# Layer-norm sums of two output projections run up by VectorE in PSUM instead of by TensorE for every block

**Profile.** How to read it: one execution, slowest core, us unless ns; L and a number is a source line. 1 busy time by engine, 2 the same in 40 slices (tenths; PEclk the granted TensorE clock), 3 DMA queues, 4 the chain that set the end, 5 groups by cost and what they waited for, 6 DMA issues and landing times.

```text
span 5023.8 us, 67580 instructions; the slowest of 8 cores (4989.8 to 5023.8 us)
## 1 busy us (share of the span) xinstructions
PE 4710.1 (94%) x21444; PEld 2035.4 (41%) x21444; DVE 3279.9 (65%) x4063; ACT 2808.9 (56%) x3028; POOL 198.8 (4%) x280
## 2 busy tenths in 40 slices
PE   4789999999989997799999999999999999999996
PEld 1334444444434442344444444444444444334441
DVE  2965555555531117798899899899889889941116
ACT  6323333333420002488988988988888898930000
POOL 0000000000000000100000000000001000000000
PEclk8989999999999999999999999999999999999997
DMA  8742322322294443713114041221404110264444
GB/s 227 184 85 55 63 53 44 63 53 43 47 260 73 72 72 119 145 22 54 29 26 67 16 69 21 43 41 26 67 13 72 21 29 13 78 163 81 73 74 142
DMA packets 183704, 363.88 MB, mean 72 GB/s; under 512 B 95552, under 2 KB 111296, under 8 KB 172736
## 3 DMA queue, kind: packets, MB, share of 16 engines
q0 software_dynamic: 39744, 187.78, 21.4%
q1 hardware_dynamic: 143616, 171.78, 12.4%
HBM read 477.01 MB, written 49.28 MB: 105 GB/s over the span
## 4 chain that ended last, share of the span: by engine, by line
PE 70%; DVE 11%; issue 7%; ACT 5%; DMA 5%; SPq 1%; DVEq 0%; ACTq 0%; POOLq 0%
PE PS L841 17%; PE PS L421 15%; PE PS L1154 12%; PE PS L1168 11%; PE PS L1132 7%; ACT b_p L1216 4%; DVE b_da L1253 4%; PE PS L566 2%; PE PS L549 2%; DMA xn<-xT 2%; DMA a_vg<-a_cb 1%; DVE TR L1013 1%; DVE xn L353 1%; PE PS L920 1%; DVE b_da L1313 1%
## 5 line engine op out<-in xcount | busy, mean ns | idle before, releaser
L1216 ACT ACTIVATE b_p<-PS 128x1024 bf16<-128x1024 f32 x2048 | 2053.0, 1023 | 285.9 <-PE PS L1154 195.6
L1154 PE MATMUL PS<-b_q,b_kt 128*128 128x512 bf16 x4096 | 1217.6, 379 | 47.3 <-ACT b_p L1216 44.3
L1168 PE MATMUL PS<-b_p,b_vg 128*128 128x512 bf16 x4096 | 1218.2, 379 | 0.3 <-ACT b_p L1216 0.3
L1253 DVE TENSOR_TENSOR b_da<-b_da,b_tmp 128x1024 f32<-128x1024 f32 x960 | 1169.2, 1218 | 6.6
L421 PE MATMUL PS<-xn,a_w 128*128 128x512 bf16 x4096 | 970.3, 383 | 39.5 <-DVE xn L353 27.0
L841 PE MATMUL PS<-CTX,w_wo 128*128 128x512 bf16 x4096 | 898.0, 380 | 1.4 <-ACT b_rec L1206 1.1
L1317 DVE TENSOR_TENSOR b_tmp<-b_p 128x1024 bf16<-128x1024 bf16 x960 | 661.0, 689 | 208.4 <-ACT b_p L1216 190.1
L1132 PE MATMUL PS<-xn,b_w 128*128 128x512 bf16 x2048 | 701.7, 381 | 47.2 <-DVE xn L1413 23.6
L1154 PEld LDWEIGHTS PS<-b_q,b_kt 128*128 128x128 bf16 x4096 | 369.0, 97 | 613.2 <-issue 248.9
L860 DVE TENSOR_TENSOR TR<-TR,PS 128x1024 f32<-128x1024 f32 x64 | 78.1, 1221 | 811.8 <-PE PS L841 761.9
L421 PEld LDWEIGHTS PS<-xn,a_w 128*128 128x128 bf16 x4096 | 398.5, 98 | 511.6 <-issue 78.8
(11 more groups left out here) (115 smaller groups left out, 2555.5 us busy)
## 6 DMA issues: line engine op xcount, KB each, us to landing
x_s<-xT SPq DMA_DIRECT2D x64, 512.0 KB, 5.3
a_w<-wqaR POOLq DMA_DIRECT2D x32, 1024.0 KB, 10.1
w_wo<-woaR POOLq DMA_DIRECT2D x64, 512.0 KB, 6.2
b_w<-wqbR POOLq DMA_DIRECT2D x32, 1024.0 KB, 8.7
w_wo<-wobR POOLq DMA_DIRECT2D x64, 512.0 KB, 6.2
xn<-xT SPq DMA_DIRECT2D x32, 512.0 KB, 14.8
TR<-xT SPq DMA_DIRECT2D x32, 512.0 KB, 25.4
trd<-TR SPq DMA_DIRECT2D x32, 512.0 KB, 2.7
```

The costliest lines, as they stand in the source:

```text
L1154: mm = e.matmul(SPS[s % 2][:, half_cols(i)], BKT[:, kc % RING, (2 * t + i) % 16, :], BQ[:, h % 4, half_cols(hf)], start=True, stop=True)
L1168: mm = e.matmul(CPS[u % 2], BVG[:, kc % RING, z * 128:(z + 1) * 128], BP[:, s % PRING, half_cols(i)], start=(t == 0 and i == 0), stop=(t = ...
L1216: e.activation(BP[:, s % PRING, :], SPS[s % 2], AF.Exp, bias=-CSTAB, scale=INVSQ).then_inc(b_exp, 1)
L1253: e.tensor_tensor(DA[:], DA[:], TMP[:, P % 2, :], ALU.add).then_inc(b_acc, 1)
```

**Old kernel.**

| | us |
|---|---|
| median of 3 runs | 5017.8 |
| lowest and highest run | 5016.54, 5022.2 |
| the profiled execution | 5025.35 |
| span of its slowest core (core 1) | 5023.8 |
| spans of the eight cores | 4989.8 to 5023.8 |
| TensorE busy, share of the span | 4710.1 (94%) |
| VectorE busy | 3279.9 (65%) |
| ScalarE busy | 2808.9 (56%) |
| line 841 (projection matmuls) on the chain that ended last | 17% of the span |

**Task.**

```python
x = L0_attn_a_hidden_states                       # 4 x 2048 x 4096
x = x + attn_a(layernorm(x), Wq, Wk, Wv, Wo_a)    # ends in  out @ Wo.T   (projection k = 0)
x = x + ffn(layernorm(x), A, B, Wr, br)
x = x + attn_b(layernorm(x), Wq, Wo_b, kv_cache, block_table)   # ends in  ctx @ Wo  (k = 1)
x = x + ffn(layernorm(x), A, B, Wr, br)

def layernorm(x, eps=1e-5):
    m = mean(x, axis=-1); v = var(x, axis=-1)     # over the 4096 features
    return (x - m) / sqrt(v + eps)
```

**Patch.** In each projection the first 31 blocks are no longer summed over the partitions one by one. VectorE adds each new block, in float32, to a running sum held in `SUM`, and ScalarE's squares, now float32 in the same SBUF that held the two bf16 tiles, to another in `SQS`. After the 31st block VectorE splits each of the two sums into a bf16 value and its bf16 rest; TensorE sums both parts over the partitions, four matmuls per sum, behind the first and behind the second half of the last block. The last block's own copy and squares are summed by four matmuls as before. The results lie in other PSUM regions (`SUMF`, `SQF`), which `act_stat` and `dve_stat` now read. Waits on `l_st` elsewhere only change their counts. The helper `pe_stats` stays in use in `pe_mix`.

```diff
                    ("b_cs", [128, 2, TOK], BF16)])
         MREP, RREP, BCS = T["l_m"], T["l_r"], T["b_cs"]
         WO = E(nc.sbuf_tensor("w_wo", [128, 3, 16, 128], BF16))
-        WXB = E(nc.sbuf_tensor("w_xb", [128, TOK], BF16))
-        WXQ = E(nc.sbuf_tensor("w_xq", [128, TOK], BF16))
+        WX = E(nc.sbuf_tensor("w_x", [128, 2, TOK], BF16))
+        WXB, WXQ = WX[:, 0, :], WX[:, 1, :]
+        WXF = WX[:].rearrange("p a b -> p (a b)").bitcast(F32)
         ATS = E(nc.sbuf_tensor("n_at", [128, NCHUNK, 128], BF16))
         WRS = E(nc.sbuf_tensor("n_wr", [128, NCHUNK, 8], BF16))
...
         w_mm = sem("w_mm")
         w_tr = [sem(f"w_tr{i}") for i in range(4)]
         w_add = sem("w_add")
+        w_as = sem("w_as")
+        w_aq = sem("w_aq")
+        w_hi = sem("w_hi")
+        w_lo = sem("w_lo")
         w_cp = sem("w_cp")
         w_sq = sem("w_sq")
         l_st = sem("l_st")
+        l_sp = sem("l_sp")
         l_m = sem("l_m")
         l_v = sem("l_v")
         l_l = sem("l_l")
...
         yps = [PS0[:, 0:TOK], PS0[:, TOK:SEQ]]
         SUM, SQS = PS1[:, 0:TOK], PS1[:, TOK:SEQ]
+        SUMF, SQF = yps[0], SUM
+        NACC = NCHUNK - 1
         def column(k, i):
...
                                           CTX[:, h, half_cols(j)],
                                           start=(h == 0), stop=(h == NH - 1))
                     mm.then_inc(w_mm, 1)
-                if oc > 0:
-                    e.wait_ge(w_cp, o)
-                    e.wait_ge(w_sq, o)
-                    pe_stats(e, oc - 1, WXB, WXQ)
-            e.wait_ge(w_cp, NCHUNK * (k + 1))
+                    if oc == NACC:
+                        out = (SUMF, SQF)[hs]
+                        e.wait_ge(w_lo, 2 * k + hs + 1)
+                        for j in range(2):
+                            e.matmul(out[:, half_cols(j)], OND[:],
+                                     WXB[:, half_cols(j)], start=True, stop=False)
+                        for j in range(2):
+                            mm = e.matmul(out[:, half_cols(j)], OND[:],
+                                          WXQ[:, half_cols(j)], start=False,
+                                          stop=False)
+                        mm.then_inc(l_sp, 1)
+            e.wait_ge(w_cp, k + 1)
+            for j in range(2):
+                e.matmul(SUMF[:, half_cols(j)], OND[:], WXB[:, half_cols(j)],
+                         start=False, stop=True)
             e.wait_ge(w_sq, NCHUNK * (k + 1))
-            pe_stats(e, NCHUNK - 1, WXB, WXQ)
-
-        def dve_wo(e, k, st0):
+            for j in range(2):
+                mm = e.matmul(SQF[:, half_cols(j)], OND[:], WXQ[:, half_cols(j)],
+                              start=False, stop=True)
+            mm.then_inc(l_st, 1)
+        def dve_wo(e, k):
             for i in range(NCHUNK):
-                o, oc = NCHUNK * k + i, column(k, i)
+                o, oc, a = NCHUNK * k + i, column(k, i), NACC * k + i
                 if i % 8 == 0:
                     e.wait_ge(w_tr[oc // 8], 128 * (k + 1))
                 e.wait_ge(w_mm, 2 * (o + 1))
                 e.tensor_tensor(TR[:, oc, :], TR[:, oc, :], yps[i % 2],
                                 ALU.add).then_inc(w_add, 1)
                 e.wait_ge(w_add, o + 1)
-                if i > 0:
-                    e.wait_ge(l_st, st0 + i)
-                e.tensor_copy(WXB[:], TR[:, oc, :]).then_inc(w_cp, 1)
-
-        def act_wo(e, k, st0):
+                if i == NACC:
+                    break
+                if i == 0:
+                    e.tensor_copy(SUM, TR[:, oc, :]).then_inc(w_as, 1)
+                    e.wait_ge(w_sq, o + 1)
+                    e.tensor_copy(SQS, WXF).then_inc(w_aq, 1)
+                else:
+                    e.wait_ge(w_as, a)
+                    e.tensor_tensor(SUM, SUM, TR[:, oc, :], ALU.add
+                                    ).then_inc(w_as, 1)
+                    e.wait_ge(w_sq, o + 1)
+                    e.wait_ge(w_aq, a)
+                    e.tensor_tensor(SQS, SQS, WXF, ALU.add
+                                    ).then_inc(w_aq, 1)
+                if i == NACC - 1:
+                    e.wait_ge(w_aq, a + 1)
+                    for x, total in enumerate((SUM, SQS)):
+                        if x == 1:
+                            e.wait_ge(l_sp, 2 * k + 1)
+                        e.tensor_copy(WXB, total).then_inc(w_hi, 1)
+                        e.wait_ge(w_hi, 2 * k + x + 1)
+                        e.tensor_tensor(WXQ, total, WXB, ALU.subtract
+                                        ).then_inc(w_lo, 1)
+            e.wait_ge(l_sp, 2 * k + 2)
+            e.tensor_copy(WXB, TR[:, column(k, NACC), :]).then_inc(w_cp, 1)
+        def act_wo(e, k):
             for i in range(NCHUNK):
                 e.wait_ge(w_add, NCHUNK * k + i + 1)
-                if i > 0:
-                    e.wait_ge(l_st, st0 + i)
-                e.activation(WXQ[:], TR[:, column(k, i), :], AF.Square
+                out = WXF
+                if i == NACC:
+                    e.wait_ge(l_sp, 2 * k + 2)
+                    out = WXQ
+                elif i > 0:
+                    e.wait_ge(w_aq, NACC * k + i)
+                e.activation(out, TR[:, column(k, i), :], AF.Square
                              ).then_inc(w_sq, 1)
         def act_stat(e, n):
-            e.wait_ge(l_st, NCHUNK * (n + 1))
-            e.copy(MREP[:], SUM).then_inc(l_m, 1)
+            e.wait_ge(l_st, (1, 1 + NCHUNK, 2 + NCHUNK)[n])
+            e.copy(MREP[:], SUM if n == 1 else SUMF).then_inc(l_m, 1)
             e.wait_ge(l_v, 2 * n + 2)
             e.activation(RREP[:], RREP[:], AF.Ln, bias=EPSC[:]).then_inc(l_l, 1)
             e.wait_ge(l_l, n + 1)
...
             e.wait_ge(l_m, n + 1)
             e.tensor_tensor(RREP[:], MREP[:], MREP[:], ALU.mult).then_inc(l_v, 1)
             e.wait_ge(l_v, 2 * n + 1)
-            e.tensor_tensor(RREP[:], SQS, RREP[:], ALU.subtract).then_inc(l_v, 1)
+            e.tensor_tensor(RREP[:], SQS if n == 1 else SQF, RREP[:], ALU.subtract).then_inc(l_v, 1)
         BBS, XM = F["n_bb"], F["n_xm"]
...
                 for oc in range(NCHUNK):
                     e.wait_ge(n_add, oc + 1)
                     if oc >= 2:
-                        e.wait_ge(l_st, NCHUNK + oc - 1)
+                        e.wait_ge(l_st, oc)
                     e.activation(NXQ[:, oc % 2, :], TR[:, oc, :], AF.Square
                                  ).then_inc(n_sq, 1)
...
                 if u == 0:
                     e.wait_ge(n_add, oc + 1)
                     if oc >= 2:
-                        e.wait_ge(l_st, NCHUNK + oc - 1)
+                        e.wait_ge(l_st, oc)
                     e.tensor_copy(NXB[:, oc % 2, :], TR[:, oc, :]
                                   ).then_inc(n_cp, 1)
...
             @block.scalar
             def _(e):
                 act_a(e)
-                act_wo(e, 0, 0)
+                act_wo(e, 0)
                 act_stat(e, 0)
                 act_mix(e, 0)
                 act_stat(e, 1)
                 act_b(e)
-                act_wo(e, 1, 2 * NCHUNK)
+                act_wo(e, 1)
                 act_stat(e, 2)
                 act_mix(e, 1)
...
             def _(e):
                 e.memset(EPSC[:], EPS).then_inc(const_set, 1)
                 dve_a(e)
-                dve_wo(e, 0, 0)
+                dve_wo(e, 0)
                 dve_stat(e, 0)
                 dve_mix(e, 0, 0)
                 dve_stat(e, 1)
...
                     e.tensor_tensor(XN3[:, c, :], TR[:, c, :], MREP[:],
                                     ALU.subtract).then_inc(x3, 1)
                 dve_b(e)
-                dve_wo(e, 1, 2 * NCHUNK)
+                dve_wo(e, 1)
                 dve_stat(e, 2)
                 dve_mix(e, 1, 2)
     return nc
```

**Effect.** The edit saved 0.99% of the run time.

| | kernel before | changed kernel |
|---|---|---|
| runs, us | 5016.5 to 5022.2 (4 runs) | 4964.0 and 4974.9 |
| ratio of these, 95% interval | | 0.9901 [0.988, 0.9923] |
| profiled execution, us | 5025.35 | 4974.93 |
| span of its slowest core, us | 5023.8 (core 1) | 4973.3 (core 5) |
| TensorE busy, us (share) | 4710.1 (94%) | 4664.8 (94%) |

The changed kernel is faster by about 1%, some 50 us.

A forecast was written before the change was run, and what follows sets the result against it. The prediction took TensorE to set the pace in both projections. Its terms, 50.0 + 2 + 0.8 - 0.5, about 52 us, came off 5017.8 to give 4966 us, range 4957 to 4975 us.

The forecast's parts named there:

- 232 matmul slots of TensorE: Both projections: 116 fewer matmuls in each, at 0.2155 us per matmul, take 50.0 us straight off the chain.
- VectorE's new work: Projection blocks: two more passes of 1.22 us and two short waits, estimated 5 us in a block of 13.8 us.
- The way to slower that the prediction named: Both projections: VectorE's PSUM sum traffic holds up TensorE's writes, adding 151 us, time about 5117 us; chance of slower 0.02.
- The tight place: Last block's first half: add, two accumulations and first sum's split take about 6.8 us, against 6.9 us of TensorE work.
- the 0.5 us set aside for a miss: Split of the first sum, last block: a miss costs tenths of a microsecond; 0.5 us subtracted in the sum.
- 2 us for TensorE's wait near the start of both projections: Near the start, trunk late: TensorE waits only for the add, about one 1.06 us square less; 2 us for both.
- The gain at the very end: Each projection's end: last block's sums follow copy and square as before, two matmuls already under way; 0.4 us each.

**Why the prediction was right.**

The forecast was 4966 us, 52 us faster, with a range of 4957 to 4975; the runs lay at 4964.0 and 4974.9 us, the second just inside the range, and at 4966.0 and 4967.8 us when the changed kernel ran again. The ratio of 0.9901 [0.988, 0.9923] is about 50 us.

**The main cause: 232 matmul slots of TensorE, about 50 of the 51 us that the two projections lost.** Well inside the projections TensorE was busy all the time, at a granted clock of 1.00, and one more matmul of 512 columns cost 0.2155 us (164.00 us for 761). The Trainium skill, page "TensorE: Matmul & The Clock Gate", section "Back-to-back issue gap", gives N / 2.4 + 2.5 ns for an isolated matmul at full clock, an estimate of about 216 ns for 512 columns; the trace has 215.5 in a stream. For a sustained stream the same section gives about 131 ns at 512 columns; this trace does not show that, and the measurement decides. The change took 116 matmuls out of each projection: 116 x 0.2155 = 25.0 us, and the second projection went from 473.4 to 448.2 us, 25.2 less, the first from 475.3 to 449.5, 25.8 less. With 116 matmuls per projection put back into the changed kernel, reading other data and waiting for nothing new, the second projection took 473.5 us again, with all of VectorE's new sums still there. So it was the slots, and not the waits of TensorE for the copy and the squares of each block, which the change removed as well.

**VectorE's new work was free, as forecast.** The prediction put it into VectorE's idle time. Two passes of 1.23 us a block went into a wait of about 12.6 us before each add, which is now 9.98 us. With these passes cut to 8 of 1024 tokens, 175 ns each, the second projection took 448.1 us against 448.2: they cost the end nothing. The way to slower that the prediction named, VectorE's reads and writes of the sums in PSUM holding TensorE up for 151 us, did not occur; in a window of 150 us with VectorE busy for 40 instead of 20 us, TensorE issued 696 or 697 matmuls as before. The Trainium skill, page "PSUM — Partial Sum Buffer", section "Summary: rules for kernel authors", asks that PSUM be read in a different bank, or at least a different quadrant, while a matmul runs; the sums lie in another half of PSUM than the two product buffers, and no run here tried them in the same one.

**The tight place held, with some luck.** While TensorE makes the first half of the last block, VectorE must add the 31st block, add it and its square to the two sums, and split the first sum. The prediction put the end of that split 6.8 us behind the start of the add, against 6.9 us of TensorE's work. It took 6.5 us (4841.81 to 4848.30 on core 1, second projection), because three of the four hand-overs cost less than 0.17 us, and TensorE went on without a wait at 4848.44. The prediction had left out that the add starts behind the start of that half: by an estimate of 0.27 us (4848.44 - 32 x 0.2155 = 4841.54). With hand-overs of 0.17 us the split would have come about 0.15 us late; the two errors offset each other, and the 0.5 us set aside for a miss was not needed.

**The term that was mis-sized: 2 us for TensorE's wait near the start of both projections.** The prediction took 6.5 us of wait before the sums in the first projection and 1.8 us in the second for waits for a late trunk, and counted about one square, 1.06 us, as saved in each. The timeline puts the 1.8 us at the end of the second projection, at 4917.07 us: TensorE, done with everything else, waits for the last block's square. It belongs to the tail that the change keeps; after the change the same wait is 1.48 us, for the last block's copy. So the second projection had no wait near its start to win back. In the first, of the 6.5 us on core 1, 4.67 were at the start. First the kernel before, then the changed one, core 1:

```profile
...
1450.22 1.22 DVE L860 TENSOR_TENSOR TR<-TR,PS 128x1024 f32<-128x1024 f32 x1 [29.86 <-DMA TR<-xT]
...
1452.73 1.01 PE L820 MATMUL PS<-w_xb,OND 128*128 128x512 bf16 x2 [4.67 <-ACT w_xq L872]
1453.54 1.06 PE L823 MATMUL PS<-w_xq,OND 128*128 128x512 bf16 x2
1454.39 15.67 PE L841 MATMUL PS<-CTX,w_wo 128*128 128x512 bf16 x64
...
1443.18 1.22 DVE L883 TENSOR_TENSOR TR<-TR,PS 128x1024 f32<-128x1024 f32 x1 [30.63 <-DMA TR<-xT]
...
1444.66 16.06 PE L851 MATMUL PS<-CTX,w_wo 128*128 128x512 bf16 x64 [4.64 <-DVE TR L883]
...
```

There the mechanism was right. Before, TensorE went on 2.51 us behind the start of VectorE's first add (1452.73 - 1450.22), after, 1.48 us behind it (1444.66 - 1443.18): 1.03 us less, the square that it no longer waits for. Two things kept that from showing. The trunk's arrival sets when the add starts, and in this trace of the changed kernel it came 0.73 us later behind the first projection matmul (31.66 against 30.93 us), which left 0.30 us. And the granted clock of TensorE, having stood 4.67 and 4.64 us, is 0.50 right behind the wait in both kernels, the lower of its two levels (1.2 GHz). It is the third value from the end in these windows, the kernel before first, then the changed one:

```profile
...
1452.73:1454.39 1.66, 1.66 (x4) 0.55 (x5) 0.63 (x1) 0.00 (x0) 0.00 (x0) 0.50 1.00 239
...
1444.66:1446.30 1.64, 1.64 (x4) 0.55 (x5) 1.64 (x2) 0.89 (x1) 0.00 (x0) 0.50 1.07 267
...
```

Before, the four sums ran at that clock and took 1.66 us, not 0.86. Now the third block's own matmuls do, and that block takes 16.06 us in place of 15.67, so half of the 0.80 us is lost again. Core 1 won 0.30 + 0.80 - 0.39 = 0.71 us beyond the counted slots. Such a wait stood on four of the eight cores before and on three after; the others had none to win back. So the 25.8 us that the first projection lost in the mean are less clean than the 25.2 of the second: core 3 lost 31.5, having waited 4.01 us before and not at all after, and core 5 lost 23.1, its trunk coming 2.64 us later than before.

The gain at the very end (from the last projection matmul's start to the copy of the mean, 4.17 us before and 3.83 after, on core 1) was nearly as forecast, 0.34 us a projection in place of 0.4. The sum for the second projection is then 25.0 + 0.34, about 25.3 us, measured 25.2.

**What lies outside the sum.** The stage ahead of the first projection, with the same code, took 1400.6 to 1413.9 us in the mean over the cores in seven traces, and 1391.9 to 1421.9 us on single cores. It was 5.4 us longer in the first trace of the changed kernel than in that of the kernel before, and in a second pair, on one chip, 1.3 us longer in the changed kernel than in the one with the matmuls put back. That scatter is a tenth of the gain and more than all the small terms together; what causes it was not looked into. So that the runs came within a few us of 4966 is in part chance. On the chip where the changed kernel ran again, the kernel before took 5025.2 and 5025.9 us, so that the gain there was 58.6 us; with the 232 matmuls put back the kernel stayed 10.9 us below those runs, and on another chip about 5 us below the kernel before, a difference that its interval does not tell from none. What makes up these us is open; it lies outside the projections' 51 us.

**What to carry to other kernels.**

Where TensorE is full, as here, a handful of small matmuls per block costs their issue slots, whether they read a fresh result or data that has long been there, and even where they wait for nothing; multiply their number by the spacing measured in a full stretch. A sum over partitions that is needed only once can be put together elementwise by an engine that waits for TensorE anyway, and summed over the partitions at the end. Before counting a wait as won back, look up in the timeline where in the stage it lies: a total over the stage does not tell the start from the end. A wait for data that comes late on some cores is won back on those cores alone.

**What the runs showed of the hardware that was not expected.**

A cast of 128x1024 float32 to bf16 took VectorE 1.23 us from PSUM (the first step of a split, line 905 of the changed kernel) and 0.69 us from SBUF (the copy of the last block, line 910). The Trainium skill, page "VectorE: DVE Perf Modes", section "Why PSUM operands drop a tier", says that a float32 operand in PSUM holds VectorE to its basic rate, and the two rows agree. The prediction had taken 1.22 us for every pass of the tight place, the cast among them, which fitted because that cast reads PSUM.
